# Four graph layers: the third layer's second product in float32, its copy out on VectorE

**Profiler page.** One profiled execution on the slowest core, in us unless ns is written; L12 is line 12 of the kernel. 1 busy time (PEld: TensorE's weight loads), 2 busy tenths in 40 slices (PEclk: granted clock), 3 DMA queues, 4 the chain that ended last, 5 costly groups with the idle time before them and its releaser, 6 DMA issues. The chain is left out here.

```text
span 1564.2 us, 28123 instructions
## 1 busy us (share of the span) xinstructions
PE 1433.5 (92%) x9396; PEld 1096.3 (70%) x9396; DVE 1059.2 (68%) x2145; ACT 928.9 (59%) x1682; POOL 268.6 (17%) x406
## 2 busy tenths in 40 slices
PE   5999999979999999999499644999999999999997
PEld 4888888868888888888387432666666666666664
DVE  5988899833242333421677863888988898888896
ACT  3666666642141231411334865988888898888896
POOL 2244344310010000100540021011111111111112
PEclk9999999989999999999799765999999999999999
DMA  7000000000000000000000003322222323131310
GB/s 218 1 1 1 0 0 0 0 25 1 1 0 0 0 0 0 0 0 0 13 1 0 0 0 74 82 68 62 63 65 63 71 53 82 43 89 35 88 39 15
DMA packets 39940, 48.98 MB, mean 31 GB/s; under 512 B 8480, under 2 KB 26272, under 8 KB 39840
## 3 DMA queue, kind: packets, MB, share of 16 engines
q1 hardware_dynamic: 39456, 46.89, 12.3%
q10 hardware_dynamic: 384, 0.79, 0.2%
HBM read 9.90 MB, written 4.19 MB: 9 GB/s over the span
## 5 line engine op out<-in xcount | busy, mean ns | idle before, releaser
L1576 DVE CUSTOM_DVE_ANT_0 l_e_s<-l_pS,keep_neg_a 128x1024 f32<-128x1024 f32 x256 | 312.2, 1220 | 29.9 <-PE l_pS L1455 22.9
L1524 ACT ACTIVATE l_e_s<-l_e_s,l_rmin 128x1024 f32<-128x1024 f32 x256 | 296.2, 1157 | 18.6 <-DVE l_rmin L1576 17.9
L1438 PEld LDWEIGHTS l_pE<-keep_ident,l_e_s 128*128 128x128 f32 x2048 | 220.6, 141 | 108.4 <-issue 103.2
L1438 PE MATMUL l_pE<-keep_ident,l_e_s 128*128 128x128 f32 x2048 | 280.1, 280 | 7.1 <-issue 5.3
L679 PE MATMUL l_ps<-graph_a2t,l_n_hi 128*128 128x512 f32 x512 | 201.3, 393 | 4.4 <-DVE l_n_lo L802 4.4
L679 PE MATMUL l_ps<-graph_a2t,l_n_lo 128*128 128x512 f32 x512 | 200.5, 392 | 0.0
L1455 PE MATMUL l_pS<-l_k,l_q 128*128 128x512 f32 x512 | 192.7, 458 | 7.8 <-DMA l_q<-l_lo_s 7.8
L1532 ACT COPY l_et<-l_pE 128x512 f32<-128x512 f32 x256 | 149.8, 585 | 36.1 <-PE l_pE L1438 33.2
L1469 PE MATMUL l_pV<-l_et,l_v_n 128*32 128x256 f32 x2048 | 155.7, 389 | 0.0
L1585 DVE COPY l_et<-l_pE 128x512 f32<-128x512 f32 x192 | 132.3, 689 | 25.2 <-PE l_pE L1438 23.9
L140 POOL TENSOR_TENSOR l_ln_ve<-l_ln_mv,l_ln_consts 128x2 f32<-128x2 f32 x64 | 12.9, 202 | 691.1 <-DVE l_ln_mv L127 691.1
(11 more groups left out here) (225 smaller groups left out, 2582.6 us busy)
## 6 DMA issues: line engine op xcount, KB each, us to landing
l_q<-l_hi_s SPq DMA_DIRECT2D x128, 64.0 KB, 2.0
l_q<-l_lo_s SPq DMA_DIRECT2D x124, 64.0 KB, 2.0
l_k<-l_hi_s SPq DMA_DIRECT2D x56, 128.0 KB, 2.4
l_k<-l_lo_s SPq DMA_DIRECT2D x56, 128.0 KB, 2.5
keep_x_all<-in_x SPq DMA_DIRECT2D x8, 512.0 KB, 7.1
l_a_f<-in_adj SPq DMA_DIRECT2D x8, 512.0 KB, 10.1
out_x<-l_y SPq DMA_DIRECT2D x32, 128.0 KB, 1.8
l_k<-l_k SPq DMA_DIRECT2D x12, 128.0 KB, 2.8
```

The costliest lines, as they stand in the source:

```text
L1438: last = nc.tensor.transpose(pE[k][:, j * P:(j + 1) * P], e_s[:, st % 4, (4 * k + j) * P:(4 * k + j + 1) * P], keep.ident[:])
L1524: nc.scalar.activation(e_s[:, st % 4, :], e_s[:, st % 4, :], ACT.Exp, bias=rmin[:, st:st + 1], scale=-1.0, accum_out=rsum[:, st // 8, st % ...
L1576: nc.vector.tensor_tensor_reduce(out=e_s[:, st % 4, :], in0=pS[st % 2][:].rearrange("p a b -> p (a b)"), in1=keep.neg_a[:, 2 * ib + i2, :] ...
```

**Old kernel.**

| what | value |
|---|---|
| median of 3 executions | 1573.17 us (1572.59 to 1579.14) |
| span of the profiled execution | 1564.2 us |
| TensorE busy | 1433.5 us (92% of the span) |
| VectorE busy | 1059.2 us (68%) |
| ScalarE busy | 928.9 us (59%) |
| first rectification starts | 864.29 us |
| last statistics of the product start, 2 in 1.29 us | 906.01 us |
| second batch norm's terms start | 907.33 us |

**Reference program.**

```python
def _L2_gnn_ref(features, A, W1, b1, g1, be1, W2, b2, g2, be2):
    ...
    agg = jnp.einsum('nm,bmd->bnd', A_hat, features)
    x = agg.reshape(-1, d)
    h = jax.nn.relu(_batchnorm(x @ W1.T + b1, g1, be1))   # 256 channels
    out = h @ W2.T + b2                                   # 128 channels
    out = _batchnorm(out, g2, be2)
    return out.reshape(b, n, -1)
...
x = _layernorm(x + _L2_gnn_ref(...), axis=-1)
```

**Change tried.** Rectified values go to TensorE as they are, in float32, with W2 in float32: 4 products per graph in place of 12. The tiles r_hi and r_lo and their three passes per graph are gone, and ScalarE's copy out is now a VectorE pass. No engine runs a graph ahead any more by its own order; ScalarE still waits for the product two graphs back before it overwrites a tile. In the weight preparation, W2 is copied out of PSUM on its own and is not split.

```diff
--- before.py
+++ after.py
@@ -861,7 +861,7 @@
         H = W1.shape[0]
         KH = H // P
         w1, w2 = m.sb("w1", [P, KH, C]), m.sb("w2", [P, H])
-        wt_f = m.sb("wt_f", [P, 2 * H])
+        wt_f = m.sb("wt_f", [P, H])
         expo = m.sb("expo", [P, NT])
         cols, diag, deg, edge, edge_inv = (m.sb(n, [P, NT]) for n in ("cols", "diag", "deg", "edge", "edge_inv"))
         dpart = m.sb("dpart", [P, NT])
@@ -913,7 +913,8 @@
                 nc.scalar.activation(keep.a2t[:, mt, :], pt[:, mt % 4, :], ACT.Copy, scale=-1.0,
                                      accum_out=cols[:, mt:mt + 1]).then_inc(s["ev_done"], 1)
             act.wait_ge(s["w_ps"], 1)
-            nc.scalar.copy(wt_f[:], pw[:]).then_inc(s["wt_done"], 1)
+            nc.scalar.copy(wt_f[:], pw[:, 0:H]).then_inc(s["wt_done"], 1)
+            nc.scalar.copy(l2.w2[:], pw[:, H:2 * H]).then_inc(s["wt_done"], 1)
 
         @block.vector
         def _(dve):
@@ -939,7 +940,8 @@
             dve.wait_ge(s["own"], 1)
             nc.vector.scalar_tensor_tensor(out=deg[:], in0=dpart[:], scalar=2.0, in1=diag[:], op0=ALU.add, op1=ALU.subtract).then_inc(s["deg_done"], 1)
             dve.wait_ge(s["wt_done"], 1)
-            split_weights(nc, dve, ((wt_f[:, 0:H], l2.w1_hi[:], l2.w1_lo[:]), (wt_f[:, H:2 * H], l2.w2_hi[:], l2.w2_lo[:])), s["w_split"])
+            split_weights(nc, dve, ((wt_f[:], l2.w1_hi[:], l2.w1_lo[:]),), s["w_split"])
+            dve.wait_ge(s["wt_done"], 2)
 
 
 def layer2_hidden(nc, keep, l2):
@@ -1109,14 +1111,12 @@
         t2 = norm_tiles(Mem(nc, ctx, "l2p"), 1)
         stats2 = m.sb("stats2", [P, NB * HALVES * 6])
         r_f = m.sb("r_f", [P, 2, KH, N])
-        r_hi, r_lo = m.sb("r_hi", [P, 2, KH, N], F32R), m.sb("r_lo", [P, 2, KH, N], F32R)
         z = r_f[:, :, 0, :]
         y = r_f[:, :, 1, :].rearrange("p g (t c) -> p g t c", c=C)
         norm = RowNormScalar(m, NT)
         ps = [m.ps(f"ps{k}", [P, HALVES, BANK]) for k in range(2)]
         pz = [m.ps(f"pz{k}", [P, HALVES, BANK]) for k in range(2)]
-        s = {n: m.sem(n) for n in ("expo_done", "passed", "own1", "var1", "rstd1", "bn1", "own2", "var2", "rstd2", "bn2", "r_done", "r_hi0", "r_hi1",
-                                   "r_lo", "o_ps", "o_done", "stats", "z_done", "z_ps", "y_done")}
+        s = {n: m.sem(n) for n in ("expo_done", "passed", "own1", "var1", "rstd1", "bn1", "own2", "var2", "rstd2", "bn2", "r_done", "o_ps", "o_done", "stats", "z_done", "z_ps", "y_done")}
         oT = l2.hT[:, 0, :]
         block = ctx.enter_context(nc.Block())
 
@@ -1145,12 +1145,13 @@
         def _(pe):
             def product(at):
                 b, par = at(0)
+                if not isinstance(b, int) or b >= 2:
+                    pe.wait_ge(s["o_done"], b - 1)
                 for n in range(HALVES):
                     for k in range(KH):
-                        pe.wait_ge(s["r_lo"], b * KH + k + 1)
-                        for i, (w, v) in enumerate(((l2.w2_hi, r_hi), (l2.w2_hi, r_lo), (l2.w2_lo, r_hi))):
-                            last = nc.tensor.matmul(ps[par][:, n, :], w[:, k * P:(k + 1) * P], v[:, par, k, n * BANK:(n + 1) * BANK],
-                                                    start=k == 0 and i == 0, stop=k == KH - 1 and i == 2)
+                        pe.wait_ge(s["r_done"], b * KH + k + 1)
+                        last = nc.tensor.matmul(ps[par][:, n, :], l2.w2[:, k * P:(k + 1) * P], r_f[:, par, k, n * BANK:(n + 1) * BANK],
+                                                start=k == 0, stop=k == KH - 1)
                 last.then_inc(s["o_ps"], 1)
 
             def turn(at):
@@ -1172,18 +1173,9 @@
                 for k in range(KH):
                     nc.scalar.activation(r_f[:, par, k, :], l2.hT[:, k, bass.ds(b * N, N)], ACT.Relu,
                                          bias=t1["shift"][:, k:k + 1], scale=t1["scale"][:, k:k + 1]).then_inc(s["r_done"], 1)
-                act.wait_ge(s["r_done"], (b + 1) * KH)
-                nc.scalar.copy(r_hi[:, par, 1], r_f[:, par, 1]).then_inc(s["r_hi1"], 1)
 
             def first(at):
-                if ahead := at(1):
-                    rectify(*ahead)
-                if now := at(0):
-                    b, par = now
-                    act.wait_ge(s["o_ps"], b + 1)
-                    act.sem_inc(s["passed"], 1)
-                    nc.scalar.activation(oT[:, bass.ds(b * N, N)], flat(ps[par]), ACT.Identity,
-                                         bias=l2.p2[:, 0:1]).then_inc(s["o_done"], 1)
+                rectify(*at(0))
 
             def second(at):
                 if now := at(0):
@@ -1198,7 +1190,7 @@
                     norm.scalar(nc, act, y[:, par], keep.x_all[:, bass.ds(b * BC, BC)].rearrange("p (t c) -> p t c", c=C), b, par)
 
             act.wait_ge(s["bn1"], KH)
-            over_graphs(act, 1, 0, first)
+            over_graphs(act, 0, 0, first)
             act.wait_ge(s["bn2"], 1)
             over_graphs(act, 0, 2, second)
 
@@ -1208,23 +1200,15 @@
                 batch_norm_terms(nc, dve, l2.stats[:, k, :], l2.p1[:, 1, k:k + 1], l2.p1[:, 2, k:k + 1], t1,
                                  (s["own1"], s["var1"], s["rstd1"]), k, s["bn1"])
 
-            def split(b, par):
-                for k in range(KH):
-                    if k == 0:
-                        dve.wait_ge(s["r_done"], b * KH + 1)
-                        nc.vector.tensor_copy(r_hi[:, par, k], r_f[:, par, k]).then_inc(s["r_hi0"], 1)
-                    dve.wait_ge(s[f"r_hi{k}"], b + 1)
-                    nc.vector.tensor_tensor(r_lo[:, par, k], r_f[:, par, k], as_f32(r_hi[:, par, k]), ALU.subtract).then_inc(s["r_lo"], 1)
-
             def first(at):
-                if ahead := at(1):
-                    split(*ahead)
-                if now := at(0):
-                    b, par = now
-                    dve.wait_ge(s["o_done"], b + 1)
-                    for n in range(HALVES):
-                        nc.vector.bn_stats(stats2[:, bass.ds((b * HALVES + n) * 6, 6)],
-                                           oT[:, bass.ds(b * N + n * BANK, BANK)]).then_inc(s["stats"], 1)
+                b, par = at(0)
+                dve.wait_ge(s["o_ps"], b + 1)
+                dve.sem_inc(s["passed"], 1)
+                nc.vector.tensor_scalar(oT[:, bass.ds(b * N, N)], flat(ps[par]), l2.p2[:, 0:1], None, ALU.add).then_inc(s["o_done"], 1)
+                dve.wait_ge(s["o_done"], b + 1)
+                for n in range(HALVES):
+                    nc.vector.bn_stats(stats2[:, bass.ds((b * HALVES + n) * 6, 6)],
+                                       oT[:, bass.ds(b * N + n * BANK, BANK)]).then_inc(s["stats"], 1)
 
             def second(at):
                 b, par = at(0)
@@ -1235,7 +1219,7 @@
                 dve.wait_ge(s["y_done"], b + 1)
                 norm.vector(nc, dve, y[:, par], b, par)
 
-            over_graphs(dve, 1, 0, first)
+            over_graphs(dve, 0, 0, first)
             dve.wait_ge(s["stats"], NB * HALVES)
             batch_norm_terms(nc, dve, stats2[:], l2.p2[:, 1:2], l2.p2[:, 2:3], t2, (s["own2"], s["var2"], s["rstd2"]), 0, s["bn2"])
             over_graphs(dve, 0, 0, second)
@@ -1250,7 +1234,7 @@
         l2.stats = m.sb("stats", [P, H // P, NB * HALVES * 6])
         l2.dinv, l2.dinv_all = m.sb("dinv", [P, NT]), m.sb("dinv_all", [P, N])
         l2.w1_hi, l2.w1_lo = m.sb("w1_hi", [P, H], F32R), m.sb("w1_lo", [P, H], F32R)
-        l2.w2_hi, l2.w2_lo = m.sb("w2_hi", [P, H], F32R), m.sb("w2_lo", [P, H], F32R)
+        l2.w2 = m.sb("w2", [P, H])
         l2.p1 = m.sb("p1", [P, 3, H // P])
         l2.p2 = m.sb("p2", [P, 3])
         layer2_graph(nc, W1, b1, g1, be1, W2, b2, g2, be2, W_next, keep, l2)
```

**Estimate beforehand.** The slowest engine sets the period: VectorE's 2.7 us per graph, or TensorE's up to 3.4 us at half clock. The stage shortens by 11 to 17 us; 1573.2 less 15 is 1558 us, range 1553 to 1565 us.

**Effect.** Change in run time: -0.87%.

The changed kernel takes 1560.82 us (median of 4, 1556.66 to 1561.54) against 1574.26 us (median of 4, 1572.59 to 1579.14) before: ratio 0.9913, 95% interval 0.9887 to 0.9939.

| | before | after |
|---|---|---|
| span of the profiled execution | 1564.2 us | 1554.9 us |
| its own time | not recorded | 1556.66 us |
| first rectification starts | 864.29 us | 864.51 us |
| second batch norm's terms start | 907.33 us | 898.01 us |
| stretch between the two | 43.04 us | 33.50 us |

The account below looks back on a forecast made before the run.

Parts of the forecast that it names:

- That ScalarE and VectorE, not TensorE, bounded the loop before: Loop over graphs before the change: ScalarE carries 4.6 us per graph, while TensorE is busy but mostly waits for the split.
- TensorE mostly waited: Loop before the change: TensorE waits mostly for the split, its granted clock moving between two levels, 0.68 in one stretch.
- VectorE at about 2.7 us per graph: Changed loop: two statistics (1.3 us), copy out of 1024 columns (1.22 us) and about 0.2 us of handing over.
- These four so take 1.7 to 3.4 us: TensorE's float32 products per graph, priced at 0.43 us each at full clock and about 0.85 us at half clock.
- The first product ends near 869 us: Start of the changed loop: eight periods follow, ending the stage near 890.5 us (2.7 us each) or 896 us (3.4 us).
- The milder miss: TensorE in the changed loop: a float32 product costs its whole recorded 0.9 to 1.2 us at half clock, losing most gain.
- the load that the prediction assumed: TensorE in the changed loop: four float32 products per graph at 0.43 us each, 1.7 us at full clock.
- the forecast from periods of 2.7 us: Changed loop at VectorE's pace: eight periods after the first product end the stage near 890.5 us, against 907.3 us before.
- 0.7 us from the weight preparation: Weight preparation, ahead of the loop: it loses one split, claimed to save 0.7 us.
- The strongest way to the other side: Changed loop: rectification, half-clock product, copy out and statistics run one after another; stage 66 us, kernel 1596 us; slower 0.02.

**Why the predicted time held, and which terms of its sum did not.**

The main cause of the measured gain: the split of the rectified values into high and low parts is gone. Before, rectifications, casts, subtractions, the copy out and the statistics added up to 4.6 us on ScalarE and 4.4 us on VectorE per graph, and the stretch from the first rectification to the second batch norm's terms, which holds the loop over 8 graphs, took 43.04 us. Now TensorE's float32 products set 3.43 us per graph, and the same stretch takes 33.50 us. With the float32 product alone, the copy out left on ScalarE, it took 33.27 us and the kernel 1561.25 us (ratio 0.9937, interval 0.9917 to 0.9956). With the copy moved to VectorE alone it took 48.90 us and the kernel 1576.09 us (ratio 1.0036, interval 1.0025 to 1.0048).

- That ScalarE and VectorE, not TensorE, bounded the loop before: right in the main. TensorE's work per graph rose from 12 x 0.23 = 2.8 us to 3.43 us, and the time fell. That TensorE mostly waited goes too far: in two of the seven distances between copies out, 5.44 and 5.25 us against 4.36 us in four others, ScalarE waited for TensorE. TensorE's fp32r instructions mostly started 0.43 us apart there, which is half clock, and the granted clock in these windows was 0.78 and 0.76. By these distances about 2 us of the old stretch, an estimate, were the clock's. Two of ScalarE's copies in the kernel before:

```profile
882.64 1.12 ACT L1185 ACTIVATE l_hT<-l2o_ps,l_p 128x1024 f32 x1 [0.99 <-PE l2o_ps L1152]
...
892.25 1.12 ACT L1185 ACTIVATE l_hT<-l2o_ps,l_p 128x1024 f32 x1 [0.80 <-PE l2o_ps L1152]
```

- VectorE at about 2.7 us per graph: right as its own cost, but it did not set the pace. With half of the product left out, and again with each product as one fp32r instruction, copies and statistics followed each other every 2.62 us. The copy of 1024 columns took 1.28 us, 0.06 us more than the residual addition from PSUM that it was sized by.
- "These four so take 1.7 to 3.4 us", said of TensorE's four float32 products per graph: wrong, and the step that failed. The prediction read two rows of float32 products in the fourth layer, in which instructions start 0.43 us apart, as one instruction per product. Two records in 1.02 us are one product there: the two rows together have 8 records where the program has 4 products. The count in the changed kernel shows the same: 64 matmul records for 32 products. A float32 product of 512 columns takes 0.86 us at the full clock, four take 3.43 us; what the prediction kept for half clock is the price at the full one. The measured clock was 1.00 in every window from 870 to 895 us, so the period was 3.43 us and not between 2.7 and 3.4 us. The loop ended at 898.0 us, where 892.8 us was thought likeliest and 896 us the latest.
- "The first product ends near 869 us": 2.1 us too early, by the same price. It began at 865.80 us at half clock, and the first copy out followed at 871.12 us.
- The milder miss that the prediction named, a float32 product that costs 0.9 to 1.2 us, nearly came, with 0.86 us. It was to come from half clock and came from the second instruction, at the full clock; and it took back about a third of the gain, not most of it.
- What the missed term was worth: with only half of the product TensorE had the load that the prediction assumed, and the stretch took 26.57 us, 6.9 us less than with the whole product, where the forecast from periods of 2.7 us was 26.2 us (864.3 to 890.5 us).
- The gain as a whole was forecast as 15 us, the time as 1558 us in a range of 1553 to 1565 us. The median is 1560.8 us, 13.4 us below the kernel before in its own comparison and 9.8 us below the 15 later executions of it. The traces show 9.3 us less, so by the trace about two thirds of the forecast gain came. That the time landed within 3 us of the forecast is in part luck: 9.5 us less than the 1573.2 us that it started from would be 1563.7 us, near the end of the range. The 15 later executions of the kernel before had a median 2.5 us lower than that start.
- 0.7 us from the weight preparation, where one split is gone: wrong. GpSimd's power (1.64 us, ending at 768.36 us before and 768.55 us after) ends later than VectorE's splits (767.90 and 767.42 us) in both kernels. The next block began 0.2 us later than before, as everything ahead of it did.
- The strongest way to the other side, engines that do not overlap: it did not come. ScalarE rectified the next graphs while TensorE multiplied.

The Trainium skill states in "FP8 and Floating Point Precision", section "TensorE Precision Notes", that true FP32 takes four passes through the array. The trace agrees: 0.86 us per product is 3.7 times the 0.23 us between two fp32r products. The Trainium skill's page "TensorE: Matmul & The Clock Gate", section "Wait — 56ns, not 53.3ns?", has 215.7 ns from start to start for 512 columns once warm and 426.7 ns cold; four such passes, an estimate from that page, are 0.86 and 1.71 us per product. The trace agrees with 0.86 us at the full clock and twice 0.85 us at half.

What stays open: the fourth layer, whose code no kernel here changed, took from its first row minimum to the end of the span 592.4 us before, 593.0 us after, 598.4 us with the copy out back on ScalarE, 595.1 us with the split kept, 595.2 us with half of the product and 598.7 us with each product as one fp32r instruction. What makes these 6 us is not known. With the copy out back on ScalarE the profiled execution was 5.2 us longer than with the whole change, though its stretch was 0.2 us shorter. So the stretch, not the total, is compared above.

**What to carry to other kernels.**

Count the matmul records in the trace against the products in the program before pricing a matmul by the distance of two starts: a float32 product of 512 columns is two instructions and costs 0.86 us, the three-term fp32r product about 0.7 us. The float32 form won here all the same, since the engines that made the high and low parts bounded the loop and TensorE had room. The copy's move to VectorE earned nothing here: with the split kept it cost 5.9 us in the stretch, and with the split gone the stretch was 33.50 us with it and 33.27 us without it. Whether it would pay beside a shorter product no run shows.

**What the runs showed of the hardware.**

- TensorE's granted clock was steadier in the changed kernel. Before, TensorE stopped for the split between graphs, and stretches of 5 us showed 0.76 to 0.90 between 870 and 895 us and 1.00 from 895 to 905 us; with float32 products back to back it was 1.00 from 870 to 895 us. That the heavier load is the cause is not shown: with half of the product, TensorE recorded busy for 3.85 of the 5 us from 875 to 880 us, the clock was 1.00 too. The first graph began at half clock in both kernels, after 9.2 us (before) and 7.2 us (after) in which TensorE did nothing: in the changed kernel its product took 5.3 us from its start to the first copy out, against 3.43 us per graph later.
- With each product as one fp32r instruction, four per graph, TensorE's clock was 0.50 from 865 to 875 us. The copies out still came 2.5 us apart there (868.91, 871.44, 873.94 us): four starts of 0.43 us, 1.7 us per graph at half clock, are under VectorE's 2.62 us.
